# Layer norm 1 on two stacked chunks, convolution by 64-row pairs, split weight loads and a new order of experts and first sums

## The diff under test

Layer norm 1 puts chunk 0 of a batch in partitions 0 to 63 and chunk 1 in partitions 64 to 127, and does each of its steps once for a batch. Three columns of chunk 0 are copied ahead of chunk 1 (the halo). The convolution is four taps, each a pair of products of 64 rows (rows 0 to 63 for chunk 0, 64 to 127 for chunk 1), and the projection of the gate is a pair too. The loads that the step size needs (`s_attw`: w_x, w_dt, b_dt) have a semaphore of their own, apart from `s_attv`; the transposes of the feed-forward weights are a stage of their own, behind the delta products. Experts 0 to 3 stand around the step sums of batch 0, `first_sums(0)` comes before the tokens of batch 1, and experts 4 to 7 come after them; experts 5 and 7 use another PSUM half. Six more products on zeros (`keep_warm`) stand at two places.

```diff
+        def experts_to(k):
+            return half(ps[1][1], k % 2) if k < 4 else half(ps[1][1 - k % 2], 1)
...
-            for h in range(2):
-                load("s_convw", taps[64 * h:64 * h + 64, :, :], conv_k.rearrange("(k e) d -> e k d", e=2)[1 - h:2 - h, :, :]
-                     .broadcast_to([64, 2, DI]))
+            load("s_convw", taps[:, :, :], conv_k.rearrange("(a k) d -> a k d", a=1).broadcast_to([128, KC, DI]))
...
-            load("s_attw", alog[:, :], a_log)
-            load("s_attw", dpar[:, :], d_par.rearrange("(p a) -> p a", a=1))
-            load("s_attw", wout[:, 0, :], w_out)
+            load("s_attv", alog[:, :], a_log)
+            load("s_attv", dpar[:, :], d_par.rearrange("(p a) -> p a", a=1))
+            load("s_attv", wout[:, 0, :], w_out)
...
@@ ScalarE: square(b), rstd(b) once for a batch; its order: @@
-            square(0, 0)
-            square(0, 1)
-            rstd(0, 0)
-            rstd(0, 1)
+            square(0)
+            rstd(0)
             decay_rates()
-            tokens(1, 0)
-            act.wait_ge(ld["s_convw"], 80)
+            act.wait_ge(ld["s_convw"], 64)
             swish(0)
             softplus(0, 1)
             softplus(0, 0)
+            tokens(1, 0)
+            decay(0)
             tokens(1, 1)
-            decay(0)
             rdecay(0)
...
@@ TensorE: @@
-            def centered(b, c):
+            def centered(b):
-                for late in range(2):
-                    last = mm(half(ps[b][1], c)[64 * late:64 * late + 64, :], c_cc,
-                              tok[b][:, HL * c + 1 - late:HL * c + HL + 1 - late], start=True, stop=True)
+                for c in range(2):
+                    last = mm(half(ps[b][1], 0)[64 * c:64 * c + 64, :], c_cc, tok[b][:, HL * c + 1:HL * c + HL + 1],
+                              start=True, stop=True)
...
-            def conv(b, c):
+            def conv(b):
-                mm(half(ps[b][1], c), w_conv[:, 1, :], xn[b][:, to + 2:to + 2 + HL], start=True, stop=False)
-                mm(half(ps[b][1], c), w_conv[:, 0, :], xn[b][:, to:to + HL], start=False, stop=True).then_inc(s_xc, 1)
+                for k in reversed(range(KC)):
+                    if k == KC - 2:
+                        pe.wait_ge(s_halo, b + 1)
+                    for c in range(2):
+                        last = mm(half(ps[b][1], c), w_conv[64 * c:64 * c + 64, k, :],
+                                  xn[b][64 * c:64 * c + 64, k:k + HL], start=k == KC - 1, stop=k == 0)
+                last.then_inc(s_xc, 1)
...
             def experts(k):
+                pe.wait_ge(s_ftrc, 1)
+                if k == 5:
+                    pe.wait_ge(s_tokA, 2 * B)
+                    pe.wait_ge(s_tokB, 3 * B)
...
@@ TensorE's new order: @@
+            centered(0)
+            keep_warm(2, ps[1][0][:, 0:HL])
+            variance(0)
+            attn_weights()
             delta_weights()
+            keep_warm(4, ps[1][0][:, 0:HL])
+            conv(0)
+            residual(0)
+            tokens(1, 0, range(0, 2))
+            delta(0, 1)
+            delta(0, 0)
+            tokens(1, 0, range(2, 4))
+            ffn_weights()
             experts(0)
             experts(1)
+            first_state(0)
             experts(2)
             experts(3)
             safe_lanes(0)
             first_state_c(0)
+            tokens(1, 1, range(4))
+            tokens_last(1)
+            experts(4)
+            experts(5)
+            centered(1)
+            experts(6)
+            experts(7)
+            variance(1)
             tail(0)
             general(0)
+            conv(1)
...
@@ VectorE's new order (steps_sum(b, c) is now one chunk a call): @@
+            attn_weights()
+            norm(0)
             delta_weights()
+            out_weights()
             routes()
+            ffn_weights()
             experts(0)
             experts(1)
+            steps_sum(0, 1)
             experts(2)
             experts(3)
+            steps_sum(0, 0)
+            counted(0)
+            lanes = first_sums(0)
+            tokens(1, 0)
+            tokens(1, 1)
+            tokens(1, 2)
             experts(4)
             experts(5)
             experts(6)
             experts(7)
             first_state(0)
+            norm(1)
             general(0, lanes)
             tail_gated(0)
```

More of the change, by code:

```diff
@@ L60, in tower @@
         w_in2 = sb("w_in2", [128, 2 * DI])
-        taps = sb("taps", [128, 2, DI])
-        w_conv = sb("w_conv", [128, 2, DI])
+        taps = sb("taps", [128, KC, DI])
+        w_conv = sb("w_conv", [128, KC, DI])
         cb = sb("cb", [128, 1])
@@ L144, in half @@
             return ap[:, HL * c:min(HL * c + HL, n)]
-        names_load = ["s_const", "s_tokw", "s_attw", "s_convw", "s_wio", "s_bias", "s_ffnw", "s_route", "s_dft", "s_x00", "s_x01",
+        names_load = ["s_const", "s_tokw", "s_attw", "s_attv", "s_convw", "s_wio", "s_bias", "s_ffnw", "s_route", "s_dft", "s_x00", "s_x01",
                       "s_x10", "s_x11", "s_ws", "s_wr0", "s_wr1", "s_wr2", "s_wr3"]
@@ L152, in tower @@
         s_wtr, s_wtrc = sem("s_wtr"), sem("s_wtrc")
+        s_ftr, s_ftrc, s_halo = sem("s_ftr"), sem("s_ftrc"), sem("s_halo")
         s_wd, s_wconv, s_onehot = sem("s_wd"), sem("s_wconv"), sem("s_onehot")
@@ L337, in decay_rates @@
             def decay_rates():
-                act.wait_ge(ld["s_attw"], 96)
+                act.wait_ge(ld["s_attv"], 48)
                 step(act.activation(A[:, :], alog[:, :], ACT.Exp))
@@ L347, in tokens, with square, rstd @@
                                ACT.Copy).then_inc(s_tokA, 1)
[L349 to L357, removed]
+            def square(b):
+                act.wait_ge(s_cc, b + 1)
+                act.activation(half(slot(b, K0), 0), half(ps[b][1], 0), ACT.Square).then_inc(s_sq, 1)
+            def rstd(b):
+                act.wait_ge(s_var, b + 1)
+                act.activation(half(slot(b, K1), 0), half(ps[b][0], 0), ACT.Ln, bias=ceps[:, 0:1]).then_inc(s_ln, 1)
+                act.wait_ge(s_ln, b + 1)
+                act.activation(half(slot(b, K1), 0), half(slot(b, K1), 0), ACT.Exp, scale=-0.5).then_inc(s_rstd, 1)
             def swish(b):
@@ L362, in swish @@
                 for c in range(2):
-                    act.wait_ge(s_xc, at(b, c))
+                    act.wait_ge(s_xc, b + 1)
                     act.activation(half(u[b], c), half(ps[b][1], c), ACT.Silu, bias=cb[:, 0:1]).then_inc(s_u, 1)
@@ L465, in _ @@
             softplus(0, 0)
+            tokens(1, 0)
+            decay(0)
             tokens(1, 1)
-            decay(0)
             rdecay(0)
[L469 to L472, removed]
+            square(1)
+            rstd(1)
             tail_decay(0)
@@ L523, in token_weights, with tokens, attn_weights, ffn_weights @@
                 last.then_inc(s_weff_mm, 1)
-            def tokens(b, k):
+            def tokens(b, k, rows):
                 if b == 0:
                     pe.wait_ge(s_weff, 4)
+                elif k == 1:
+                    pe.wait_ge(s_exc, 4)
                 pe.wait_ge(ld[f"s_x{b}{k}"], 32 + 32 * k)
-                for q in range(4):
+                for q in rows:
                     last = mm(half(ps[b][0], k), weff[:, q, :, :], xs[:, b, 8 * k:8 * k + 8, V * q:V * q + V],
                               start=q == 0, stop=q == 3)
-                last.then_inc(s_tok, 1)
+                if rows[-1] == 3:
+                    last.then_inc(s_tok, 1)
             def tokens_last(b):
                 if b == 1:
-                    pe.wait_ge(s_exc, 8)
+                    pe.wait_ge(s_exc, 4)
                 pe.wait_ge(s_wlast, 1)
                 mm(ps[b][1][:, 0:V], wlast[:, :], xlast[:, b, :], start=True, stop=True).then_inc(s_tok, 1)
-            def small_weights():
-                pe.wait_ge(ld["s_attw"], 96)
-                nc.tensor.transpose(ps[1][1][0:RK, 0:DI], wx[:, 0:RK], ident)
+            def attn_weights():
+                pe.wait_ge(ld["s_attw"], 48)
+                nc.tensor.transpose(ps[1][1][0:RK, 0:DI], wx[:, 0:RK], ident).then_inc(s_wtr, 1)
+            def ffn_weights():
                 pe.wait_ge(ld["s_wio"], 48)
-                nc.tensor.transpose(ps[1][1][:, 128:128 + HID], wi2[:, :, :], ident)
-                nc.tensor.transpose(ps[1][1][:, 256:256 + DM], won[:, :], cst[0:DM, C_ID:C_ID + DM])
+                nc.tensor.transpose(ps[1][1][:, 512:512 + HID], wi2[:, :, :], ident)
+                nc.tensor.transpose(ps[1][1][:, 640:640 + DM], won[:, :], cst[0:DM, C_ID:C_ID + DM])
                 pe.wait_ge(ld["s_ws"], 16)
                 for l in range(NL):
-                    last = nc.tensor.transpose(ps[1][1][:, 512 + HID * l:512 + HID * l + HID], wsh[:, l, :], ident)
-                last.then_inc(s_wtr, 1)
+                    last = nc.tensor.transpose(ps[1][1][:, 704 + HID * l:704 + HID * l + HID], wsh[:, l, :], ident)
+                last.then_inc(s_ftr, 1)
             def delta_weights():
```

(134 more changed lines are left out.)

## The computation

```python
h = tok(x, W)                                # patches, rfft, linear: [2, 1024, 64]
z = (h - mean(h)) / sqrt(var(h) + 1e-5)      # layer norm 1, over the 64 features
x_int, res = split(z @ W_in)                 # 128 + 128
xc = silu(causal_depthwise_conv(x_int, conv_k, taps=4) + conv_b)
dl, Bm, Cm = split(xc @ W_x)                 # 16, 64, 64
delta = softplus(dl @ W_dt + b_dt)
# selective scan with state 64: reversed cumsum of delta * A, e = exp(.),
# x = cumsum(delta * u * B * e) / (e + 1e-12), y = sum_n x * C
h = h + ((y + xc * D) * silu(res)) @ W_out
# routed feed-forward: 2 layers, 16 experts, routed by groups of tokens
h = h + ffn(layernorm(h))
```

## The kernel as it stood

| | us |
|---|---|
| median of 3 runs | 128.82 |
| lowest, highest | 127.46, 130.77 |
| the profiled execution: its time | 126.09 |
| the profiled execution: its span | 124.2 |

### One profiled run, no edit

One profiled execution on the slowest core, in us unless ns is written; L12 is line 12 of the kernel. 1 busy time (PEld: TensorE's weight loads), 2 busy tenths in 40 slices (PEclk: granted clock), 3 DMA queues, 4 the chain that ended last, 5 costly groups with the idle time before them and its releaser, 6 DMA issues.

```text
span 124.2 us, 2052 instructions
## 1 busy us (share of the span) xinstructions
PE 107.2 (86%) x612; PEld 54.6 (44%) x612; DVE 72.7 (59%) x123; ACT 60.9 (49%) x93; POOL 42.6 (34%) x74
## 2 busy tenths in 40 slices
PE   6993996999999985999691699987796999999990
PEld 2461342344546432243240223345382496476790
DVE  1050023136976899989999993999997341004411
ACT  0420033492629937786999228999034920412200
POOL 0002999900850644277880055486000000000000
PEclk9999599999999999999999869999999975569995
DMA  2999999999950013223140513221300002000012
GB/s 54 209 214 276 192 203 234 221 191 244 291 131 0 0 45 127 84 87 119 52 158 11 169 42 127 84 90 45 130 3 0 0 18 63 12 0 0 5 29 56
DMA packets 18114, 12.47 MB, mean 100 GB/s; under 512 B 5256, under 2 KB 17944, under 8 KB 18104
## 3 DMA queue, kind: packets, MB, share of 16 engines
q1 hardware_dynamic: 15606, 10.41, 35.2%
q10 hardware_dynamic: 1730, 1.21, 4.5%
q0 software_dynamic: 768, 0.72, 3.0%
HBM read 7.62 MB, written 0.52 MB: 66 GB/s over the span
## 4 chain that ended last, share of the span: by engine, by line
PE 38%; DVE 24%; DMA 13%; ACT 10%; issue 6%; POOL 5%; SPq 1%; DVEq 0%
DMA xs<-in_x 8%; DMA wout<-in_L_attn_W_out 6%; PE ps L675 4%; PE ps L698 4%; PE ps L694 4%; PE ps L649 3%; PE ps L531 3%; PE ps L599 2%; PE ps L643 2%; DVE xs L924 2%; PE ps L639 2%; DVE xs L941 2%; DVE xn L999 2%; DVE ytail L1006 2%; DVE xn L995 2%
## 5 line engine op out<-in xcount | busy, mean ns | idle before, releaser
L313 POOL COPY wsel<-wexp x32 | 17.7, 593 | 12.1 <-issue 12.0
L531 PE MATMUL ps<-xs,weff 128*128 128x512 f32 x32 | 16.0, 653 | 1.9 <-DMA xs<-in_x 1.9
L1013 DVE COPY xs<-ps 128x512 f32<-128x512 f32 x6 | 4.1, 690 | 12.1 <-PE ps L684 11.9
L346 ACT ACTIVATE tok<-ps 64x512 f32<-64x512 f32 x4 | 4.1, 1028 | 14.1 <-PE ps L531 14.1
L531 PEld LDWEIGHTS ps<-xs,weff 128*128 128x128 f32 x32 | 6.4, 208 | 9.7 <-issue 9.7
L443 ACT ACTIVATE xs<-ps 128x512 f32<-128x512 f32 x8 | 4.8, 595 | 11.0 <-PE ps L675 11.0
L863 DVE COPY tok<-ps 64x448 f32<-64x448 f32 (+2 forms) x6 | 4.1, 735 | 10.0 <-PE ps L531 10.0
L675 PE MATMUL ps<-wsel,xs 128*32 128x128 f32 x256 | 9.9, 303 | 0.0
L639 PE MATMUL ps<-xs,wout 128*128 128x512 f32 x8 | 4.7, 672 | 4.9 <-DVE xs L1008 4.8
L716 PE MATMUL ps<-warm 128*128 128x512 bf16 x21 | 6.9, 495 | 1.2 <-DVE warm L812 1.2
L675 PEld LDWEIGHTS ps<-wsel,xs 128*32 128x32 f32 x256 | 7.4, 121 | 1.2 <-issue 0.4
(11 more groups left out here) (153 smaller groups left out, 219.1 us busy)
## 6 DMA issues: line engine op xcount, KB each, us to landing
wsel<-wexp SPq DMA_DIRECT2D x32, 128.0 KB, 2.0
xs<-in_x SPq DMA_DIRECT2D x6, 512.0 KB, 13.3
wrn<-in_L_ffn_Wr SPq DMA_DIRECT2D x4, 512.0 KB, 11.7
xs<-in_x ACTq DMA_DIRECT2D x2, 512.0 KB, 8.7
out_tokens<-xs SPq DMA_DIRECT2D x4, 128.0 KB, 2.0
cst<-shape_constants POOLq DMA_DIRECT2D x1, 224.0 KB, 9.2
early<-in_L_tok_W ACTq DMA_DIRECT2D x2, 72.0 KB
early<-in_L_tok_W SPq DMA_DIRECT2D x2, 72.0 KB
```

Of the source, the lines that this page charges most:

```text
L313: pool.tensor_copy(wsel[:, bass.ds(i * 4 + k, 1), :, :], wexp[:, bass.ds(picked[k], 1), :, :]).then_inc(s_sel0, 1)
L531: last = mm(half(ps[b][0], k), weff[:, q, :, :], xs[:, b, 8 * k:8 * k + 8, V * q:V * q + V], start=q == 0, stop=q == 3)
```

## Measured

Change in run time: +3.5%.

| | before | after |
|---|---|---|
| median of 10 runs, us | 127.36 | 132.85 |
| lowest, highest, us | 124.41, 130.77 | 128.72, 134.18 |
| profiled execution: time, span | 126.09, 124.2 | 135.73, 133.9 |
| ratio | | 1.035, 95% interval 1.020 to 1.050 |

The change makes the kernel slower; whether by more than 2% is just not settled, as the interval begins at 1.0196. Over an execution the granted TensorE clock was 0.88 to 0.94 of full speed in both kernels, and 0.878 in the profiled one of the change. The ratio compares only the faster executions of each kernel, those within 1.5% of its fastest; the profiled one of the change is not among them, and a kernel further down that had too few of them is given by its median and range.

What follows compares the result with a forecast made beforehand. Bound by one engine after another, from 41.6 us to the tail at 59.36 by VectorE. Terms -2.1, +3.3 and +0.8 at the tail's start and -1.5 to -2 behind it gave no change: 128.8 us, range 126.2 to 131.3.

Steps and rivals of the forecast that it cites:

- Step sums start near 40.3 instead of 41.6: Batch 0, VectorE: earlier convolution mostly not cashed, as token and delta products, transposes and experts 0 and 1 stand ahead.
- the early convolution: Batch 0, TensorE: convolution counted at 4 us, ending near 30.5; activations leading to step sums finish about 5 us earlier.
- First sums end near 52.5: Batch 0, VectorE: first sums end near 52.5 instead of 54.6 us, with experts 2 and 3 between the step sums.
- About 0.7 us of waiting stand behind them; first state near 57.5: After first sums: experts 4 to 7 (2.6 us), token copies (1.7) and waiting put first state at 57.5 instead of 56.3.
- The tail starts 2 us later: Gated tail of batch 0 starts near 61.3 instead of 59.36 us, after first state and batch 1's normalization.
- the slower case: GpSimd product of batch 0 stretches first state by about 0.8 us, clock gives nothing back: 131.6 us; slower had chance 0.18.
- The clock gives back 1.5 to 2 us: Batch 1, TensorE: less idle time ahead of the four products at 70.78 (3.28 us, 1.9 warm) returns about 1.5 us.
- -2.1, +3.3, +0.8 and -1.5 to -2: Forecast's sum in us: first three terms at the tail's start, the last behind it; together no change.

## Looking back

### Why the prediction was wrong

The prediction was 128.8 us in a range of 126.2 to 131.3 and no change; measured were 132.85 us and a ratio of 1.035 (1.020 to 1.050), slower. The main cause is the new order of the work on the engines, above all on VectorE and TensorE: with the order of the kernel before put back (and four zero products taken out), and the new layer norm, the 64-row pairs and the split loads kept, the kernel took 125.29 us, ratio 0.983 (0.973 to 0.993). The layout is not the cause: with the old layout in the new order it took 133.03 us. Nor are the zero products: without all six the change took 133.78 us.

How the order costs time: up to the step sums (the reversed sums of delta) VectorE has to wait for a chain of others, convolution on TensorE, swish and softplus on ScalarE. Before, the eight expert additions (0.65 us each) and a token copy stood in that wait. In the new order VectorE is idle there (11.2 us in the profile of the change, 8.65 us where TensorE kept its full clock), and six of the eight additions and all token copies come later, when VectorE sets the time. The work is nearly the same, so it is idle time that tells the kernels apart. From 31 us to the start of the gated tail of batch 0:

| kernel | tail starts, us | VectorE busy, us | idle, us |
|---|---|---|---|
| before | 59.36 | 24.9 | 3.5 |
| new layout, old order | 60.30 | 24.1 | 5.2 |
| only experts 0 to 3 moved into the wait | 63.64 | 22.9 | 9.8 |
| change, 16 zero products more, full clock up to the tail | 63.92 | 23.3 | 9.7 |
| only experts 4 to 7 and tokens ahead of first sums | 64.37 | 24.1 | 9.3 |
| old layout, new order | 65.99 | 23.7 | 11.3 |
| change without its six zero products | 68.56 | 23.4 | 14.1 |
| the change | 69.45 | 23.4 | 15.0 |

The fourth row is the change with 16 more products on zeros in TensorE's idle time behind expert 3. Its granted clock was 1.00 from 21.6 us to the tail, and it is meant below by "at full clock". First sums and first state are two steps of state 0 of the scan. Point by point:

- "Step sums start near 40.3 instead of 41.6": the mechanism was right, that the early convolution is not cashed since experts 0 and 1 and the transposes stand ahead. At full clock it was 41.24; in the profile of the change 44.2, because the convolution took 5.86 us instead of the 4 that I counted. The pair itself was priced well: at full clock the eight products took 3.7 us for either batch.
- "First sums end near 52.5": 53.0 at full clock, 56.0 in the profile of the change, 54.7 before. Part of this gain is a stretch that only moved: before, the first scan of the step sums ran beside the GpSimd product and took 2.18 us, in the change 1.22.
- "About 0.7 us of waiting stand behind them; first state near 57.5": from first sums to first state it took 1.66 us before, and I had 5.0. It was 5.55 us at full clock, so the term was nearly right there: 1.9 us of token copies, 2.8 of additions and 0.9 of waits. In the profile of the change it was 8.12 us, as the token product came late too, a wait of 2.41 us.
- "The tail starts 2 us later": 4.6 us at full clock, 10.1 in the change. This is the step that failed most at full clock: for first state and normalization I had 3.8 us (the 3.0 of before and 0.8), and they took 5.3. I put the stretch by the GpSimd product into the slower case alone, at 0.8 us, and it is 1.4: the two products of first state took 2.97 us instead of 1.57 while GpSimd multiplied from 64.35 to 66.57. The stretch was there in each kernel whose last expert came after first sums. With experts 4 to 7 put ahead, the two took 1.65 us, and a scan of the step sums took 2.42 instead of 1.28 us: the stretch had moved, not gone. The second product of first state took 2.37 us and ended 0.5 us behind the GpSimd product. By the Trainium skill, SBUF — State Buffer, section "Who interferes with whom", a VectorE instruction with two SBUF inputs contends with a GpSimd instruction that reads SBUF, as they share a port pair that is an exclusive lock. The trace agrees for first state: both of its operands are in SBUF.
- "The clock gives back 1.5 to 2 us": the step that failed in its mechanism. The first pair of state products of batch 1 did fall from 3.28 to 1.87 us (1.4 us; for more there was no row). But the idle time ahead of it only moved: the second pair, behind 2.5 us of TensorE idle time, rose from 1.97 to 3.26 us, and to 3.57 at full clock ahead. From the tail of batch 0 to the tail of batch 1 nothing came back: 28.6 us in the change and 27.7 at full clock, against 27.4 before; in the change the step sums of batch 1 also waited 1.29 us for softplus. From the first tail to the end it was 64.45 us in the change and 63.68 at full clock, against 64.84: only 0.4 and 1.2 us back. They arose behind the second tail (35.8 and 36.0 us against 37.5), where the feed-forward input products took 2.58 and 2.90 instead of 3.78 us, so the little that came back did so for another reason than the forecast one. And I counted only the idle time that shrinks. The new order opened others: 4.2 us between experts 3 and the count, after which state products took 3.73 and token products 4.80 us, where 16 zero products in it brought 1.94 and 3.60. The granted clock from 31 us to the tail was 1.00 before and 0.86 after, a mean over stretches at 1.2 and at 2.4 GHz. By the Trainium skill, TensorE: Matmul & The Clock Gate, section "Why this matters for your kernels", idle gaps between bursts of matmuls are to be kept short, as the clock falls to half otherwise; the rows behind the 4.2 us agree.

In sum, with the terms as I had them: -2.1, +3.3, +0.8 and -1.5 to -2. At full clock they are -1.6, +3.9, +2.3 and -1.2, together +3.4 us of span; in the profile of the change +1.3, +6.5, +2.3 and -0.4, together +9.7. The ratio of 1.035 would be some 4.4 us (an estimate, 0.035 of 127 us), between the two. The difference of the two profiles is clock, as far as their rows tell, but over all runs it is not resolved: the kernel with 16 zero products more has a ratio of 1.024 (1.010 to 1.038), which overlaps that of the change. The forecast slower case named the GpSimd stretch and a clock that gives nothing back, and put 131.6 us on them; it lacked the wait for the late token product.

What stays open: whether the new layout with the split loads is worth the 1.7% that it shows with the old order, or whether a part of that is the clock. In its profile the tail began 0.9 us later than before, and the gain lay behind it (63.0 us against 64.8), where the feed-forward input products ran at 2.69 instead of 3.78 us; they did so in the change too, at 2.58, and took 3.78 with the old layout in the new order. The split loads and the order of ScalarE were never changed alone.

### What to carry to other kernels

When an engine has work for two chains, ask for each piece whether it stands in a wait or in the stretch that this engine sets. Here six additions and a copy, 4.8 us, left the wait, and at full clock the tail came 4.6 us later, though the step sums began 0.4 us earlier. An order is judged by the idle time of the bounding engine up to the next meeting point, and this also counts for the gaps that it opens on TensorE, each of which can be paid again as half clock behind it. Ask as well where a shortened gap goes: here it came back ahead of the next pair of products. Halves of an order don't add up: with experts 0 to 3 alone put back the ratio was 1.029 (1.014 to 1.044), and with experts 4 to 7 and the tokens alone the kernel took 132.25 us, so neither made a difference that could be measured.

### What the runs showed of the hardware

- Pairs of 64-row products for two halves of the rows run at little more than the price of one: eight convolution products of 64x512 took 3.71 us at full clock, 0.93 us a pair, against 0.86 us for one product of 128 rows and 128x512 in the kernel before.
- The clock can differ where the work so far is the same: the convolution took 5.86 us in the change and 3.71 us in the kernel that differs from it only in products issued some 14 us later.
- A gap of 4.2 us on TensorE was followed by state products near half clock in each of three kernels (3.59 to 3.73 us instead of 1.9). A gap of 2.5 us, while TensorE waited for the GpSimd product, was followed by four instructions that took 3.30 and 3.52 us in two kernels, and 1.95 us in two others.
- A scan and two-operand instructions of VectorE stretch by up to 1.6 us beside a GpSimd product (from 0.73 to 2.32 us for a step of batch 1 of the change, which began while the product ran).
